# An earlier GELU table load, and the fourth low part of the first expert moved from GpSimd to VectorE

## The edit

A one-column GELU activation is put behind the last value copy of the softmax phase, so that the table comes there. VectorE computes all four low parts of expert 0, then chooses the experts; GpSimd begins with expert 1. The tanh is issued one tile later. Waits and counts follow.

```diff
@@ softmax phase
-        warm = sb("warm", [P, 1])
+        warm = sb("warm", [P, 2])
...
-            act.activation(warm[:, :], m.half_pi[:, :], ACT.Exp, scale=-1.0)
+            act.activation(warm[:, 0:1], m.half_pi[:, :], ACT.Exp, scale=-1.0)
...
             act.activation(av_s[:, 0:HALF], last_av[0], ACT.Copy).then_inc(avs_done.sem, 1)
+            act.activation(warm[:, 1:2], m.half_pi[:, :], ACT.Gelu_apprx_tanh)
             for c in range(2):
@@ experts phase
-        hlo_done = signal("hlo_done", E * (NF - 1))
-        hlo_pool = signal("hlo_pool", E)
+        hlo_done = signal("hlo_done", E * (NF - 1) + 1)
+        hlo_pool = signal("hlo_pool", E - 1)
...
             def low(e):
-                for c in range(NF - 1):
+                for c in range(NF - 1 + (e == 0)):
...
                     if e > 0 and c < NF - 1:
-                        act.wait_ge(hlo_done.sem, hlo_done.at((e - 1) * (NF - 1) + c + 1))
+                        act.wait_ge(hlo_done.sem, hlo_done.at((e - 1) * (NF - 1) + (e > 1) + c + 1))
+                    elif e > 1:
+                        act.wait_ge(hlo_pool.sem, hlo_pool.at(e - 1))
                     elif e > 0:
-                        act.wait_ge(hlo_pool.sem, hlo_pool.at(e))
+                        act.wait_ge(hlo_done.sem, hlo_done.at(NF))
...
-                    if n == NF + 1:
+                    if n == NF + 2:
                         tanh()
...
-                    pe.wait_ge(hlo_done.sem, hlo_done.at((NF - 1) * (e + 1)))
-                    pe.wait_ge(hlo_pool.sem, hlo_pool.at(e + 1))
+                    pe.wait_ge(hlo_done.sem, hlo_done.at((NF - 1) * (e + 1) + 1))
+                    if e > 0:
+                        pe.wait_ge(hlo_pool.sem, hlo_pool.at(e))
...
-            for e in range(E):
+            for e in range(1, E):
                 low(e)
```

## The computation

```python
def _L1_ffn_ref(x, ...):           # E=8 experts, F=512, K=2
    h = _layernorm(x, ln1_g, ln1_b)
    ...                            # softmax attention over 16 heads
    x = x + ctx @ Wo
    m = _layernorm(x, ln2_g, ln2_b)
    xt = m.reshape(-1, Dd)
    probs = jax.nn.softmax(xt @ Wg, axis=-1)
    wts, idx = jax.lax.top_k(probs, K)
    wts = wts / jnp.sum(wts, axis=-1, keepdims=True)
    h1 = jax.nn.gelu(jnp.einsum('td,edf->etf', xt, W1) + b1[:, None, :])
    ye = jnp.einsum('etf,efd->etd', h1, W2) + b2[:, None, :]
    sel = ye[idx, jnp.arange(T)[:, None], :]
    moe_out = jnp.sum(wts[..., None] * sel, axis=1)
    return x + moe_out
```

## Baseline

| what | value |
|---|---|
| median of 3 runs | 329.82 us |
| profiled execution, its own time | 328.94 us |
| its span, slowest core (all cores) | 327.0 us (324.6 to 327.0) |
| PE busy | 298.5 us (91%) |
| DVE busy | 214.6 us (66%) |
| ACT busy | 207.4 us (63%) |
| POOL busy | 102.1 us (31%) |
| low part on DVE (L1458), 48 of them | 691 ns each |
| low part on POOL (L1639), 16 of them | 1160 ns each |

### Its profile

How to read it: one execution, slowest core, us unless ns; L and a number is a source line. 1 busy time by engine, 2 the same in 40 slices (tenths; PEclk the granted TensorE clock), 3 DMA queues, 4 the chain that set the end, 5 groups by cost and what they waited for, 6 DMA issues and landing times. The chain is left out here.

```text
span 327.0 us, 6518 instructions; the slowest of 8 cores (324.6 to 327.0 us)
## 1 busy us (share of the span) xinstructions
PE 298.5 (91%) x2557; PEld 166.9 (51%) x2591; DVE 214.6 (66%) x486; ACT 207.4 (63%) x371; POOL 102.1 (31%) x147
## 2 busy tenths in 40 slices
PE   5899978999999998999978997899999998899996
PEld 3638643332323443777764885333232354477775
DVE  6695675698895064966573825479889416687555
ACT  2275122868898639998932120378789853999891
POOL 6144328598983013122121042500101001121211
PEclk9997999999999999999995879999999999999999
DMA  4329700000000000000000000000000000000001
GB/s 116 52 69 233 230 0 2 2 0 2 0 3 0 2 2 1 2 0 2 2 3 0 2 0 2 0 2 0 2 1 2 2 0 1 2 2 0 2 3 32
DMA packets 11665, 6.37 MB, mean 19 GB/s; under 512 B 3146, under 2 KB 10612, under 8 KB 11636
## 3 DMA queue, kind: packets, MB, share of 16 engines
q1 hardware_dynamic: 11636, 5.97, 7.2%
HBM read 5.70 MB, written 0.26 MB: 18 GB/s over the span
## 5 line engine op out<-in xcount | busy, mean ns | idle before, releaser
L1070 DVE TENSOR_REDUCE s_mx<-s_raw 128x2 f32<-128x1024 f32 x64 | 75.5, 1221 | 12.5 <-PE s_raw L1226 12.1
L1150 ACT ACTIVATE s_prob<-s_low 128x512 f32<-128x512 f32 x128 | 67.2, 603 | 6.9 <-PE s_low L1259 6.4
L1458 DVE TENSOR_TENSOR e_h_lo<-e_h_full,e_h_hi 128x512 bf16<-128x512 f32 x48 | 32.7, 691 | 27.7 <-ACT e_h_full L1561 27.6
L1554 ACT ACTIVATE e_h_hi<-e_hid,m_b 128x512 bf16<-128x512 f32 x64 | 47.5, 742 | 3.9 <-PE e_hid L1580 2.5
L1561 ACT ACTIVATE e_h_full<-e_hid,m_b 128x512 f32<-128x512 f32 x64 | 47.5, 743 | 0.0
L1594 PE MATMUL e_yps<-m_w_hi,e_h_hi 128*128 128x128 bf16 x232 | 41.5, 219 | 1.4 <-POOL e_h_lo L1639 1.4
L1596 PE MATMUL e_yps<-m_w_hi,e_h_lo 128*128 128x128 bf16 x232 | 41.5, 219 | 0.0
L1595 PE MATMUL e_yps<-m_w_lo,e_h_hi 128*128 128x128 bf16 x232 | 41.5, 219 | 0.0
L1639 POOL TENSOR_TENSOR e_h_lo<-e_h_full,e_h_hi 128x512 bf16<-128x512 f32 x16 | 18.6, 1160 | 69.7 <-ACT e_h_full L1561 69.7
L1259 PE MATMUL s_low<-s_q,s_k 32*128 32x512 bf16 x128 | 37.9, 380 | 1.5 <-ACT s_q L1140 1.4
L1279 PE MATMUL s_av<-s_prob,m_v_wide 128*32 128x256 f32 x448 | 35.7, 390 | 0.2
(11 more groups left out here) (365 smaller groups left out, 551.8 us busy)
## 6 DMA issues: line engine op xcount, KB each, us to landing
w_raw<-in_L_ffn_W SPq DMA_DIRECT2D x16, 256.0 KB, 6.8
m_x<-in_L_attn_x SPq DMA_DIRECT2D x1, 256.0 KB, 2.9
mx_phases<-in_L_attn_pos_phases SPq DMA_DIRECT2D x1, 256.0 KB, 4.7
out_x<-m_x SPq DMA_DIRECT2D x1, 256.0 KB, 2.3
m_w_g<-in_L_attn_Wg SPq DMA_DIRECT2D x1, 128.0 KB, 3.2
mx_w_raw<-in_L_ffn_weight SPq DMA_DIRECT2D x1, 64.0 KB, 2.6
m_w_pv<-in_L_attn_Wpv SPq DMA_DIRECT2D x1, 64.0 KB, 2.8
m_w_mk<-in_L_attn_Wk SPq DMA_DIRECT2D x1, 64.0 KB, 3.4
```

What stands on the lines that cost most here:

```text
L1070: dve.tensor_reduce(mx[:, i, h:h + 2], raw[raw_turn(m) % 2][:, :, :], AX.X, ALU.max, negate=True)\
L1150: act.activation(prob[:, prob_slot(g, i) + first + place, :], low[low_turn(m, place) % 3][:, :], ACT.Exp)\
L1458: dve.tensor_tensor(h_lo[:, e % SETS, c, :], h_full[:, c, :], h_hi[:, e % SETS, c, :], ALU.subtract)\
L1554: act.activation(h_hi[:, e % SETS, c, :], hid[n % 4][:, :], ACT.Gelu_apprx_tanh, bias=m.b1[:, e, c:c + 1])
```

## Measured

The kernel needs nearly the same time, 0.44% less.

The changed kernel takes 328.38 us (median of 11 runs), the kernel before 329.80 us (median of the 11 runs beside it). The ratio is 0.9956, 95% interval 0.994 to 0.9973: 1.45 us less of 329.8, between 0.9 and 2.0. The profiled execution took 328.81 us, with spans of 323.0 to 326.3 us over the cores. In the profile before they were 324.6 to 327.0.

What follows compares the result with a forecast made beforehand. At each experts phase's start ScalarE's GELU chain, then GpSimd's low part, bound the start of outputs; behind that TensorE. Savings of 0.4 and 0.47 us, about 0.9 a pass, twice: 329.8 to 328.0 us, range 327.4 to 328.9.

Steps and rivals of the forecast that it cites:

- The table load leaves the chain: Head of ScalarE's GELU chain: load moves into an idle gap, all 16 GELUs of the fill come 0.4 us earlier.
- The fourth low part: Before TensorE's outputs begin: GpSimd's 1.16 us becomes 0.69 on VectorE, taking off 0.47 us more per pass.
- The choice of the experts queued behind it: On VectorE: subtraction should fall from 1.13 to about 0.2 us, so the next expert's low parts start no later.
- GpSimd's part of the second expert just in time: Second expert: the part ends at 134.8 us, just ahead of TensorE's need near 135.0; up to 0.1 may be lost.
- The other side: Tables loaded again before the context copy and in the experts phase, twice: 330.7 us; slower given 0.04.
- the last one, 2 x 0.9 us: Sum over both experts phases: outputs 0.9 us earlier in each, 1.8 us off the time, 329.8 to 328.0.

## Looking back

### Why the prediction was right, and what its sum left out

The kernel became 1.45 us faster (328.38 us; ratio 0.9956, interval 0.994 to 0.9973), the forecast was 1.8 us (328.0 us). The main cause is the one forecast: at the start of each experts phase TensorE's first output comes 6.36 us after its first hidden matmul instead of 7.37, in every core and both passes.

- **The table load leaves the chain.** The forecast was 0.4 us a pass, in a gap of ScalarE that holds it. With the load moved alone, first outputs came at 6.95 us, 0.42 less, and the kernel took 328.64 us against 329.63. The copy behind the gap was not delayed: the load and its one-column activation end at 116.14 us, the copy starts at 116.49, and the stretch from the Exp warm-up to the hidden matmuls stayed 58.5 us.
- **The fourth low part, 1.16 us on GpSimd, 0.69 on VectorE.** The forecast was 0.47 us a pass. With this part and the order changed alone, first outputs came at 6.77 us, 0.60 less. The other 0.1 lies at both ends: VectorE starts on its tile 0.76 us after the GELU's start where GpSimd took 0.81 (129.19 - 128.43 against 129.32 - 128.51), and TensorE came 0.14 us behind GpSimd's end (130.62 - 130.48) but 0.06 behind VectorE's (129.94 - 129.88). By an estimate from its matmuls' distance, TensorE is itself busy with a hidden tile until then (129.44 + 2 x 0.22 = 129.88, its last matmul not being in the trace), so a still faster low part would bring next to nothing. The two savings add: 0.42 + 0.60 against 1.01 with both.
- **The choice of the experts queued behind it.** That the next expert's low parts start no later held: the first of them starts 7.69 us after the first hidden matmul instead of 7.93, still waiting for the choice, and long before TensorE needs it. The choice's subtraction was 1.13 us beside GpSimd's operation and 0.16 without it. With the choice put back ahead of the fourth low part the first output came at 7.27 us and the kernel took 329.72 us against 329.63, no gain at all, though the load was moved in it: with the part left on GpSimd it was 6.95. The part is worth having on VectorE only in front of the choice. The subtraction's end before, 129.36 + 1.13 = 130.49, is GpSimd's end, 130.48. The Trainium skill, page "SBUF — State Buffer", section "SBUF: two separate sides", calls the port pair that the two engines share "an **exclusive lock**, not a bandwidth split"; the trace agrees, a 0.16 us operation ends when the 1.16 us one does.
- **GpSimd's part of the second expert just in time.** Up to 0.1 us was allowed for it. It ended at 133.96 + 1.16 = 135.12 us and the outputs that need it started at 135.26, some 0.03 behind the last hidden matmul's slot (135.01 + 0.22) and 0.14 behind GpSimd, as at the first expert before; the rest of the phase grew by 0.05 us, 39.32 to 39.37.
- **The other side.** A second table load behind the copies was the way to a slower kernel. There is none: Copy and Identity run under the GELU table. The Trainium skill, page "ScalarE: Activation LUTs", section "Table sets: the hidden batching unit", says that cheap functions such as copy and identity are in every set; the trace agrees.

**The step that fell short** is the last one, 2 x 0.9 us taken straight to the time. The experts phases gave 2 x 0.96 = 1.92 us, and the spans of the cores became as much shorter: their mean over ten executions is 324.4 us, against 326.4 and 326.6 us in 21 and 22 executions of the kernel before (timed beside other runs). But the device time is longer than the longest span, by 1.9 to 2.1 us in each of 43 executions of the kernel before and of 7 with the load moved alone, and by 2.0 to 2.5, in the mean 2.3, in the changed kernel. It was 2.3 to 2.4 in the mean of each of four more kernels in which VectorE makes the fourth low part, in one pass or in both. So some 0.3 us of the gain is lost outside the profiled spans, in the kernels with the low part changed and not with the load alone. With the low part and the order changed alone this was most of the gap between 1.1 us won in the phases and 0.63 us in the time. No trace covers that stretch, and its cause stays open. What is left is within the noise: 1.8 and 1.92 us both lie inside the interval of 0.9 to 2.0.

**The stage between the passes** looks like another cause in the profiles, and is not one that the executions show. The linear stage that runs there, untouched, took 49.82 us after instead of 49.40, in the mean of the cores of one execution each. Its matmuls meet falls of TensorE's granted clock, from 2.4 to 1.2 GHz, the first after an idle stretch at its start (2.83 us without a matmul on core 6 after the change). By the timelines and the granted clock of every core in seven profiles, of the kernels before and after and of five with parts of the change, its length goes with where the first fall comes after the stage's start: at 1.6 to 1.9 us the stage took 49.1 to 49.2 us with 13.7 us at 1.2 GHz; at 2.0 to 2.4 it took 49.7 to 49.8, at 2.5 to 3.2 it took 49.9 to 50.2, both with 17.1 us at 1.2 GHz; at 3.3 to 3.5 it was back at 48.7 to 48.9 with 13.7, and the four cores with a fall at 3.9 to 5.0 had 48.8 to 49.2. Seven of eight cores had it at 1.8 to 2.3 us before, and all eight at 2.6 to 3.9 us after. If an earlier end of the first pass made the stage longer, a change in the first pass alone would shorten the mean span by some 0.5 us and one in the second alone by 0.96. Over 12 and 11 executions it was 1.0 (0.8 to 1.3) and 1.1 us (0.8 to 1.5). So far as these executions show, the 0.42 us belongs to the ones that were profiled, and leaving the stage out of the sum was no mistake.

### What to carry to other kernels

Where a stage starts with a chain, measure its fill between two fixed instructions (here first hidden matmul to first output): that number was the same to 0.02 us in all cores, and told 0.42 and 0.60 us apart where whole times of 329 us scatter by half a microsecond. A short operation moved to a faster engine paid here only in front of what that engine had queued. A stage that runs partly at TensorE's lower clock can differ by 1.5 us between cores and executions, so a difference of some tenths between two profiles there is no finding until the spans of many executions show it. And where a gain shows in the spans but not in the time, compare the time with the longest span.

### What was not expected of the hardware

- The linear stage, with the same instructions, took 48.7 to 50.2 us, according to where the falls of the granted clock met it. The falls are not tied to its start: they came 1.6 to 5.0 us after it. The Trainium skill, page "TensorE: Matmul & The Clock Gate", Part 1, says that the window behind the clock is free-running and does not reset when a kernel starts; the spread agrees.
- Time and longest span are not a fixed distance apart: 2.0 us in the kernel before and with the load alone, 2.3 to 2.4 in the mean of each of the five others. What fills it stands in no trace.
- A table load took 1.28 us, and the activation behind it started within 0.02 us of its end (114.64 + 1.28 = 115.92, then 115.94); ScalarE had ended its copy 0.02 us before the load. The Trainium skill, page "ScalarE: Activation LUTs", section "What ACT_TABLE_LOAD costs", adds about 1.38 us of drain to a switch; in this trace there is none of it, and the measurement decides.
